# A macaron transformer block: norm 1 by token tiles, masks as score rows, attention in four groups

## The edit

- The residual is added in the accumulators by a product with the identity, and the hidden values carry the factor 0.5. The last three blocks' down products run first for token tile 0 and then for tile 1. The split hidden values have three buffers instead of two.
- Norm 1 runs by tiles. The tokens are only centred ahead of the transposes; the root is applied behind the projections, in the operations that split queries and keys and copy values. The twenty idle products ahead of the transposes are gone.
- The tokens' order is changed so that the own tokens are tile 0. Queries and keys are projected with tokens on the partitions, split there, and then transposed by products with a rounded identity.
- The masks become 64 rows of the stacked operands (one-hot rows for queries, hidden positions for keys), so the stacks have 124 rows instead of 112; they are loaded by DMA. The bf16 mask products are gone.
- The maxima are transposed by groups of four units. GpSimd fills the first query half's rows of maxima with one operation for each group, where ScalarE had four. First and second scores have two banks each instead of three, the exponentials eight slots instead of nine.
- The residual of attention is added in the output bank, norm 2 reads that bank, and ScalarE keeps a copy.

The diff, cut to its core:

```diff
+            def query_constants(n):
+
+                rows = qp[:, n, :, :, :].rearrange("p u h q -> p (u h q)").bitcast(F32)
+                sp_.dma_start(rows[R_CONST:R_CONST + 4, :], q_pos_dram[n]).then_inc(qp_in, 16)
+                r, w = q_one_dram.shape
+                src = bass.AP(q_one_dram.tensor, 0, [[w, r], [0, NH * Q // w], [1, w]])
+                sp_.dma_start(rows[R_CONST + 4:R_ALL, :].rearrange("p (r n) -> p r n", n=w), src).then_inc(qp_in, 16)
...
+            pool.wait_ge(up_ok, NJ)
+            nc.gpsimd.memset(q_hl[:, :, 2 * CH * R_QK:GQ].bitcast(F32), 0.0).then_inc(pads_ok, 1)
+            nc.gpsimd.memset(kk[:, 2 * R_QK:R_QK + WIDE].bitcast(F32), 0.0).then_inc(pads_ok, 1)
+            pool.wait_ge(qp_in, 64)
+            for g in range(4):
+                pool.wait_ge(mts_ok, g + 1)
+                if g == 0:
+                    pool.wait_ge(s1_ok, 2)
+                nc.gpsimd.tensor_tensor(qp[MAX_ROWS, 0, CH * g:CH * (g + 1), :, :].rearrange("p u h q -> p u (h q)"),
+                                        mts[MAX_ROWS, g % 2, :].unsqueeze(1).to_broadcast([2 * CH, CH, P]),
+                                        ident[MAX_ROWS, R_MAX:R_MAX + CH].unsqueeze(2).to_broadcast([2 * CH, CH, P]),
+                                        ALU.mult).then_inc(m_pool, 1)
...
 
             nc.scalar.activation(warm[:, 3:4], warm[:, 0:1], ACT.Abs_reciprocal_sqrt)
-            root(2)
...
-
+            act.wait_ge(mean_ok, 1)
+            nc.scalar.activation(xc[:, 0, :], acc[0][:, :], ACT.Identity, bias=nmean).then_inc(xc_first, 1)
+            root(2, slice(0, 1))
+
+            def tokens(n):
+                act.wait_ge((t_first, t_second)[n], 1)
+                nc.scalar.copy(xa[:, 0:2, n * P:(n + 1) * P], t_banks[0][:, 0:2 * P].rearrange("p (k n) -> p k n", k=2)).then_inc(xa_act, 1)
+
+            tokens(0)
...
+            def query_high(g):
+                act.wait_ge(q_ok, g + 1)
+                if g == 0:
+                    act.wait_ge(qs_ok, 1)
+                nc.scalar.activation(head_parts(g)[:, :, 0:3:2, :], head_sums(g).unsqueeze(2).to_broadcast([P, 2 * CH, 2, HD]),
+                                     ACT.Copy, scale=qscale).then_inc(q_hi, 1)
...
+            act.wait_ge(xn2_ok, 1)
+            nc.scalar.copy(x2[:, :], y_bank[:, :]).then_inc(x2_ok, 1)
...
-                nc.vector.tensor_tensor(hf[0:jw(j), j % 2, :], sil[0:jw(j), j % 2, :], up_ps[0:jw(j), 0:S],
-                                        ALU.mult).then_inc(h_ok, 1)
+                nc.vector.scalar_tensor_tensor(out=hf[0:jw(j), j % 2, :], in0=up_ps[0:jw(j), 0:S], scalar=0.5,
+                                               in1=sil[0:jw(j), j % 2, :], op0=ALU.mult, op1=ALU.mult).then_inc(h_ok, 1)
...
+            def centre(n):
+                moments(n, acc[n][:, :])
+                st.wait()
+                st.did(nc.vector.bn_aggr(mv[:, n, :], stats[:, n, :]))
+                st.wait()
+                if n == 0:
+                    nc.vector.tensor_scalar(nmean, mv[:, 0, 0:1], -1.0, None, ALU.mult).then_inc(mean_ok, 1)
+                nc.vector.tensor_scalar(nwt[:, 0, n:n + 1], mv[:, n, 1:2], EPS, -0.5, ALU.add, ALU.mult).then_inc(half_ok, 1)
...
+            def tokens(n):
+                dve.wait_ge((t_first, t_second)[n], 2)
+                nc.vector.tensor_copy(xa[:, 2:4, n * P:(n + 1) * P], t_banks[1][:, 0:2 * P].rearrange("p (k n) -> p k n", k=2)).then_inc(xa_dve, 1)
...
+            dve.wait_ge(down_first_ok, 1)
+            centre(0)
+            refine(0)
+            dve.wait_ge(rs_ok, 1)
+            nc.vector.tensor_scalar(qscale, rstd[:, 0:1], HD ** -0.5, None, ALU.mult).then_inc(qs_ok, 1)
+            dve.wait_ge(down_ok, NJ)
+            centre(1)
+            nc.vector.tensor_scalar(xc[:, 1, :], acc[1][:, :], mv[:, 1, 0:1], None, ALU.subtract).then_inc(xc_second, 1)
+            tokens(0)
+            refine(1)
+            nc.vector.tensor_copy(x1[:, :], acc[0][:, :]).then_inc(x1_ok, 1)
 
             def maxima(c):
...
-                ones_ = 8 + CH * (g % 2)
-                nc.vector.tensor_tensor(qp[R_MAX:R_QK, 1, CH * g:CH * (g + 1), :, :].rearrange("p u h q -> p u (h q)"),
-                                        mts[R_MAX:R_QK, g // 2, :].unsqueeze(1).to_broadcast([PART, CH, P]),
-                                        delta[PART:2 * PART, ones_:ones_ + CH].unsqueeze(2).to_broadcast([PART, CH, P]),
+                dve.wait_ge(mts_ok, g + 1)
+                nc.vector.tensor_tensor(qp[MAX_ROWS, 1, CH * g:CH * (g + 1), :, :].rearrange("p u h q -> p u (h q)"),
+                                        mt_bank[MAX_ROWS, 0:P].unsqueeze(1).to_broadcast([2 * CH, CH, P]),
+                                        ident[MAX_ROWS, R_MAX + CH:R_MAX + 2 * CH].unsqueeze(2).to_broadcast([2 * CH, CH, P]),
                                         ALU.mult).then_inc(m_dve, 1)
 
...
+            def query_low(g):
+                dve.wait_ge(q_hi, g + 1)
+                parts_ = head_parts(g)
+                nc.vector.scalar_tensor_tensor(out=parts_[:, :, 1, :], in0=head_sums(g), scalar=qscale,
+                                               in1=parts_[:, :, 0, :].bitcast(F32), op0=ALU.mult, op1=ALU.subtract).then_inc(q_lo, 1)
...
-                maxima(c)
-            dve.wait_ge(delta_in, 16)
             high_max_rows(0)
-            for c in range(9, 12):
-                maxima(c)
+            maxima(6)
+            maxima(7)
+            maxima(8)
+            high_max_rows(1)
+            maxima(9)
+            maxima(10)
+            high_max_rows(2)
+            maxima(11)
+            normalise(0)
+            high_max_rows(3)
             for g in range(1, 4):
-                high_max_rows(g)
-            for g in range(4):
                 normalise(g)
...
+            def add_x(n):
+
+                pe.wait_ge(xt_lo, 2)
+                nc.tensor.matmul(acc[n][:, :], ident, x[:, n, :], start=True, stop=False).then_inc(x_added, 1)
+
+            def down_half(j, n):
+                for q, (a, b) in enumerate(PARTS):
+                    ins = nc.tensor.matmul(acc[n][:, :], hs[0:jw(j), j % 3, a, n * P:(n + 1) * P], w_d[0:jw(j), j, b, :],
+                                           start=False, stop=(j == NJ - 1 and q == 2))
+                return ins
...
+            add_x(0)
...
-                if j >= 2:
+                if j == 0:
+                    add_x(1)
+                if 2 <= j < NJ - 1:
                     down(j - 2)
                 if 1 <= j < NJ - 2:
                     spread_scales(2 * j + 5)
                 if 1 <= j < NJ - 1:
                     spread_down_scales(j)
-            down(NJ - 2)
-            down(NJ - 1)
-
-
-            stay_warm(20)
             for n in range(2):
-                pe.wait_ge(xn_ok, n + 3)
+                for j in range(NJ - 3, NJ):
+                    down_wait(j)
+                    ins = down_half(j, n)
+                    if n == 1:
+                        ins.then_inc(down_ok, 1)
+                if n == 0:
+                    ins.then_inc(down_first_ok, 1)
+
...
+            def token_transposes(n):
+                pe.wait_ge((xc_first, xc_second)[n], 1)
+                for half in range(2):
+                    for i in range(2):
+                        k = 2 * half + i
+                        ins = nc.tensor.transpose(t_banks[half][:, i * P:(i + 1) * P], xc[:, n, k * P:(k + 1) * P], ident)
+                    ins.then_inc((t_first, t_second)[n], 1)
+
...
+            def project_queries(g):
...
-                    ins = nc.tensor.matmul(q_banks[o // 2][:, o % 2 * P:(o % 2 + 1) * P], w_at[:, k, o * P:(o + 1) * P], own[k],
+                    ins = nc.tensor.matmul(q_banks[g][:, 0:P], own[k], w_at[:, k, g * P:(g + 1) * P],
                                            start=(k == 0), stop=(k == KT - 1))
-                if o % 2 == 1:
-                    ins.then_inc(q_ok, 1)
...
-            def select(m):
-
-                if m >= 4:
-                    pe.wait_ge(*((qp_one, 1) if m == 5 else (qp_ok, max(1, m - 4))))
-                for half in range(2):
-                    cols_ = slice(half * 2 * P, (half + 1) * 2 * P)
-                    nc.tensor.matmul(bank[4 + m % 4][0:R_ALL, cols_], sel_q[:, m, HD:P], q_hi_lo[:, 0, cols_], start=True,
-                                     stop=False, skip_group_check=True)
-                    ins = nc.tensor.matmul(bank[4 + m % 4][0:6 * HD, cols_], sel_q[:, m, 0:6 * HD], q_hi_lo[:, 1, cols_],
-                                           start=False, stop=True, skip_group_check=True)
-                ins.then_inc(sel_done, 1)
...
+            def transpose_keys():
...
+                for n, a, b in ((0, 0, 0), (0, Q, 3 * Q), (1, 0, 2 * Q), (1, Q, Q)):
+                    ins = nc.tensor.matmul(kt_bank[0:WIDE, b:b + Q], kk[:, R_QK * n:R_QK * n + WIDE], ident_r[:, a:a + Q], start=True, stop=True)
+                ins.then_inc(kt_ok, 1)
...
```

(180 more changed lines are left out.)

406 lines of the change are left out of this document (173 added, 233 removed).

## The program it belongs to

```python
x = x + 0.5 * _ffn(_layernorm(x), ...)      # gate and up, silu(gate) * up, down
x = x + _attn(_layernorm(x), Wqkv, Wo)
x = x + 0.5 * _ffn(_layernorm(x), ...)

def _attn(h, Wqkv, Wo):                     # 32 query heads of 16, one key and value head
    qkv = h @ Wqkv
    scores = einsum('bqhd,bkd->bhqk', q, k) * scale + slopes * (pos_k - pos_q)
    scores = where(pos_k <= pos_q, scores, -1e30)
    return einsum('bhqk,bkd->bqhd', softmax(scores), v).reshape(B, S, H) @ Wo
```

## Baseline

| | |
|---|---|
| time, median of 3 | 150.55 us (150.23 to 151.44) |
| span of the profiled execution, slowest core | 149.6 us (all cores 148.2 to 149.6) |
| PE busy | 137.3 us, 92% |
| DVE busy | 97.7 us, 65% |
| ACT busy | 61.8 us, 41% |
| POOL busy | 51.4 us, 34% |
| chain that ended last | PE 74%, DVE 11%, ACT 6%, DMA 4%, issue 3% |
| granted TensorE clock | 9 tenths or more in each of 40 slices |

### Profiler output for the unedited kernel

The page is one execution under the profiler, slowest core; times in us unless marked ns, Lnnn a source line. Parts: engine busy times, 40 slices in busy tenths (PEclk is TensorE's granted clock), DMA queues, the critical chain, the costliest instruction groups (busy, mean ns, idle before and its releaser), DMA issues.

```text
span 149.6 us, 2768 instructions; the slowest of 8 cores (148.2 to 149.6 us)
## 1 busy us (share of the span) xinstructions
PE 137.3 (92%) x1072; PEld 110.9 (74%) x1072; DVE 97.7 (65%) x198; ACT 61.8 (41%) x129; POOL 51.4 (34%) x60
## 2 busy tenths in 40 slices
PE   6989958769999999999999799999799899999992
PEld 2446947759999989999974778875456378889992
DVE  6899679999979999976548226896436560221312
ACT  4255354254455165524450725469956010221110
POOL 8131603997678668725872900000000000000000
PEclk9999999999999999999999999999999999999999
DMA  7649990257446335411729000000000000000002
GB/s 126 150 107 238 230 267 15 36 122 165 123 119 112 86 84 91 112 65 24 276 56 220 11 20 0 4 0 0 4 0 4 0 0 4 0 0 0 0 0 70
DMA packets 6471, 11.01 MB, mean 74 GB/s; under 512 B 1003, under 2 KB 2691, under 8 KB 6455
## 3 DMA queue, kind: packets, MB, share of 16 engines
q1 hardware_dynamic: 5315, 7.88, 20.4%
q0 software_dynamic: 864, 2.82, 9.9%
q10 hardware_dynamic: 280, 0.14, 0.3%
HBM read 10.33 MB, written 0.35 MB: 71 GB/s over the span
## 4 chain that ended last, share of the span: by engine, by line
PE 74%; DVE 11%; ACT 6%; DMA 4%; issue 3%; SPq 1%; DVEq 0%; ACTq 0%
PE bank L1099 15%; PE bank L1392 10%; PE bank L1122 9%; PE bank L1418 5%; DMA x<-x 4%; PE bank L1131 4%; PE bank L1067 3%; PE bank L1303 3%; ACT qp L631 3%; PE bank L1211 3%; PE bank L1312 2%; PE bank L1259 2%; PE bank L1286 2%; DVE w_gu L781 1%; PE bank L1077 1%
## 5 line engine op out<-in xcount | busy, mean ns | idle before, releaser
L1099 PE MATMUL bank<-xt,w_gu 128*128 128x256 f32 (+1 forms) x240 | 31.7, 283 | 0.8 <-ACT sil L571 0.8
L1099 PEld LDWEIGHTS bank<-xt,w_gu 128*128 128x128 f32 (+1 forms) x240 | 30.7, 188 | 1.4 <-ACT w_gu L556 0.9
L450 POOL TENSOR_TENSOR raw_d<-raw_d,zd 128x512 int32<-128x512 int32 (+1 forms) x11 | 14.7, 1337 | 17.7 <-issue 10.2
L1122 PE MATMUL bank<-w_d,hs 128*128 128x512 f32 (+1 forms) x66 | 16.7, 393 | 0.0
L1392 PE MATMUL bank<-w_gu,xt 128*128 128x512 f32 (+1 forms) x72 | 16.4, 377 | 0.2 <-ACT xt L665 0.2
L1131 PE MATMUL bank<-idle_b 128*128 128x512 bf16 x55 | 14.9, 423 | 1.3 <-POOL idle_b L429 1.3
L454 POOL TENSOR_TENSOR w_d<-wf,w_d 128x512 fp32r<-128x512 f32 (+1 forms) x11 | 14.3, 1299 | 1.8 <-ACT w_d L565 1.8
L1392 PEld LDWEIGHTS bank<-w_gu,xt 128*128 128x128 f32 x72 | 13.0, 188 | 2.4 <-ACT xt L665 0.5
L781 DVE TENSOR_TENSOR w_gu<-bank,w_gu 128x512 fp32r<-128x512 f32 (+1 forms) x22 | 13.9, 673 | 0.6
L774 DVE TENSOR_TENSOR bank<-raw,bank 128x512 f32<-128x512 uint8 (+1 forms) x22 | 14.0, 676 | 0.3 <-PE bank L1067 0.2
L565 ACT CAST w_d<-wf 128x512 fp32r<-128x512 f32 (+1 forms) x11 | 6.8, 621 | 17.4 <-DVE wf L794 17.4
(11 more groups left out here) (161 smaller groups left out, 233.4 us busy)
## 6 DMA issues: line engine op xcount, KB each, us to landing
raw_d<-qw_d SPq DMA_DIRECT2D x10, 256.0 KB
w_at<-w_qkv SPq DMA_DIRECT2D x1, 1088.0 KB, 6.8
w_out<-w_o SPq DMA_DIRECT2D x4, 256.0 KB, 5.1
x<-x SPq DMA_DIRECT2D x2, 256.0 KB, 4.2
raw<-qw_gu SPq DMA_DIRECT2D x2, 256.0 KB
raw<-qw_gu SPq DMA_DIRECT2D x2, 240.0 KB
raw<-qw_gu SPq DMA_DIRECT2D x2, 128.0 KB, 4.9
mask_f<-masks SPq DMA_DIRECT2D x1, 256.0 KB, 8.5
```

Source lines behind the costliest of these rows:

```text
L450: nc.gpsimd.tensor_tensor(q, q, zd[0:jw(j), j % NR, :], ALU.subtract).then_inc(d_q, 1)
L1099: nc.tensor.matmul(out, w_gu[:, j, a, k, g, 0:jw(j)], xt[:, b, k, :], start=(i == 0 and k == 0), stop=False)
L1122: ins = nc.tensor.matmul(acc[n][:, :], hs[0:jw(j), j % 2, a, n * P:(n + 1) * P], w_d[0:jw(j), j, b, :], start=(j == 0 and q == 0), stop=(j ...
```

## Measured

Run time went down by 2.9%.

The changed kernel took 147.28 us (median of 4 executions, 145.91 to 159.88) against 150.75 us (150.23 to 151.44): a ratio of 0.9714 with a 95% interval of 0.9657 to 0.9772, about 4.3 us faster. The profiled execution took 145.91 us, with a span of 144.1 us.

A forecast was written before the change was run, and what follows sets the result against it. TensorE was taken to set the end around the change; norm 1, residual, attention and the addition summed to 3.5 - 1.4 + 5 + 0.7 = 7.8 us, of which 7 were kept: 143.5 us, range 140.5 to 148.

The forecast's parts named there:

- the likeliest case: Whole kernel: 143.5 us, with a chance of 0.88 for faster by over 1%.
- the strongest way to a slower time: Behind the last down product: TensorE's clock stays low over projections and scores, some 10 us doubled, 153 us; slower 0.06.
- Norm 1: Last down products to query projections: first tile's moments, mean and transposes run under the second half; first projection 3.5 us earlier.
- The residual in the banks: Stage bounded by TensorE: two plain float32 products of 512 columns, 0.9 us each, cost 1.2 to 1.7 us.
- Attention: Scores to output projection: masks leave TensorE, row fills go to GpSimd, less residual and returning waits; 5 us net gain.
- The masks: First and second scores: twelve and eight mask products leave TensorE, about 4 us, less 0.9 us for attention's residual.
- The fills of the rows of maxima: Attention: fills of 1.28 us, four times on ScalarE and three of them in the chain, go to GpSimd.
- the earlier exponentials: Attention: groups of four units let the first exponential start earlier; no size of its own within the 5 us net.
- the new waits: Attention: two score banks instead of three and VectorE's maxima bring waits back; no size of its own within the 5 us.
- The addition of 0.70 us: Behind attention: the addition leaves the chain, 0.7 us gained.

## Looking back

### Why the prediction was right, and where it was not

The kernel went from 150.75 us to a median of 147.28 us; by the ratio of 0.9714 (interval 0.9657 to 0.9772) it gained 4.3 us. The forecast was 143.5 us, 140.5 to 148: the direction was right and the time fell in the range, but the likeliest case was missed by 3 to 4 us, and one step explains that.

**The main cause.** The gain has two sources, norm 1 overlapped with the last down products and a shorter attention, and one part of it is given back by TensorE's clock. Without the clock's fall the whole change is worth 7.5 us: with eight idle products put back into the changed kernel, behind the first tile's transposes, it took 143.04 us against 150.5 us (ratio 0.9496). The largest single part is attention, where the stretch from first score to end of the output projection fell from 25.5 to 21.4 us.

**The step that failed: a sum without the clock.** The prediction named the loss of TensorE's clock as the strongest way to a slower time, at some 10 us of doubled work, and left it out of the sum. It happened, at a third of that size and over the projections only: in all ten recorded executions of the changed kernel four to seven of the eight cores have a mean clock of 0.976 or less. TensorE waits 2.2 us behind the first tile's transposes; on seven of eight cores of the profile the clock fell to 1.2 GHz and the stretch from the first query projection to the first score took 8.9 to 10.6 us, on the eighth 7.33 us. The time is that of the slowest core, so the loss is nearly always the full one: 3.2 us in the profile, and 1.7 to 2.2% (2.6 to 3.3 us) between two measurements of the changed kernel and the one of the same with eight idle products. Taking the twenty idle products out of the old kernel, and nothing else, cost 1.56% (2.3 us; the interval leaves 0.7 to 4.0 us) with the clock at 0.50 over its projections.

**Norm 1: right in mechanism, 2.8 us instead of 3.5.** The first tile's moments, centring and transposes were to run under the second tile's down products. The moments and the centring did (75.80 to 77.63 us on the slowest core); the transposes stand behind all down products in TensorE's order and ran right after them. The first projection was put at 80.5 us, 3.5 us earlier, and began at 80.50 us, which is in part luck. The stretch from the last up product to it went from 10.1 to 7.3 us, 2.8 us; the other 0.7 us lies ahead of that product and is not a gain of the change, as the old kernel with only its idle products taken out ended it at 72.3 to 73.4 us on its eight cores, like the changed one (72.3 to 73.2 us; 72.6 to 73.9 us in the profile of before). With the order of the last down products undone in the kernel with idle products, VectorE's last copy came 0.9 us later and the kernel took 144.18 instead of 143.04 us, which includes some of the 0.8 us by which its fourteen idle products (eight in the other) outlasted the wait; the rest of the 2.8 us was not tried by itself; the chain argues for the work that no longer waits for both tiles and both roots ahead of the transposes.

**The residual in the banks: priced too high.** Its two products in the accumulators were to cost 1.2 to 1.7 us. They take 0.86 us each, and both stand in the chain of core 2 of the changed kernel, at 18.00 and 19.55 us. But from the first product to the close of the same gate and up block that core needed 24.06 us where the old kernel needed 23.56 us, so they cost some 0.5 us there, if nothing else in the stretch changed; and from there to the last up product the changed kernel is 0.3 us quicker, for a reason that no run isolates. The price was right and what they displaced was not looked up: the chain of the old kernel is on VectorE or in issue nearly throughout from 12.5 to 32 us, so most of their time fell where TensorE waited before. No run took them out alone.

**Attention: right in sign, 4.1 us instead of 5, with the parts in the wrong proportion.** The masks were to give about 4 us. Twenty bf16 products of zeros put back in their places, with the clock kept, took 4.1 us of the chain, yet lengthened it by 2.2 us and the time by 1.4 us: 1.0 us of them took the place of waits, and the products beside them got 0.95 us shorter in the chain, for a reason not shown. The old kernel's own chain of this stretch, too, holds only 3.3 us of masks. The fills of the rows of maxima, with the earlier exponentials and less the new waits, were left with some 2 us of the 5; put back on ScalarE, in the order chosen for that run, the fills lengthened the stretch by 2.9 us and the time by some 3.2 us. They held the chain because the exponentials stand behind them on the same engine: ScalarE has 6.2 us of the old chain in this stretch and 0.9 us of the new one. The two parts together exceed the 4.1 us, and the residual product added in this stretch (0.86 us in the chain) would take most of the difference; no run has both parts, and the smaller groups and the two score banks were not tried by themselves.

**Behind attention: right.** The addition of 0.70 us left the chain; the stretch to the second gate fell by 0.62 us, from 3.32 to 2.70 us. The nine idle products ahead of the second gate now end (114.43 us) just ahead of the transposes, so they are in the chain themselves.

**The sum, once more by what was measured** (stretches): 2.8 for norm 1, 0.5 for the projections at full clock, 4.05 for attention, 0.6 behind it, together 8.0 us; less 0.2 us for the stage ahead of them (0.5 us lost with the residual, 0.3 us gained) that is the 7.8 us forecast, and less up to 3.2 us for the clock on a core that falls. That the sum came out is luck: the residual's 1.4 us, counted 1.2 us too high as a loss, and the 0.5 us of the projections, which no term had, made up for 0.7 and 1 us too much for norm 1 and attention.

### What to carry to other kernels

Where idle products are removed, look in the new order for the longest time that TensorE waits, and price what stands behind it at half clock, in the sum and not as a tail risk; on eight cores the slowest one decides, so a fall that comes on some cores only is paid in nearly every execution (here 2.6 to 3.3 us). A cost worked out as instructions times duration is worth what the chain says at the place where they run: here two products of 1.7 us together, in a stretch that VectorE had held, cost some 0.5 us, and the mask products, in a loop with waits, half their price. An operation that stands ahead of the next critical one on the same in-order engine (the row fills ahead of the exponentials) can hold the chain for much of its length (here 2.9 us for 4.8 us of fills in the chain); moving it to an idle engine can pay even if that engine is hardly quicker (one GpSimd operation took 1.04 us, four of ScalarE 1.28 us).

### What the runs showed of the hardware

- A wait of 2.2 us with nothing for TensorE to do, behind 0.66 us of transposes, came before the fall of the clock on some cores and left it alone on others, in the same execution with the same program; with eight idle products in the wait no core fell. On core 5 the fall came after the wait: the window from 80 to 82 us, in which the projections had begun, has a mean of 0.72, and that from 78 to 80 us, with TensorE nearly idle, still 1.00. On core 4 it came within the wait: its clock is 0.50 from 79.75 us, and its first projection starts at 80.10 us.
- The loss came in two sizes, in both profiles of the changed kernel: 1.6 us (8.94 to 8.96 us where 7.33 us is the stretch at full clock) or 3.0 to 3.2 us (10.37 to 10.57 us).
- A plain float32 projection with 128 moving columns took 1.71 us at the lower level and 0.97 us at the higher (eight instructions each), 1.76 times for half the clock.
